# A mixture-of-experts half: tokens' rows scattered to the sorted order instead of gathered through an inverted permutation

## The edit

Each token's normalized row is kept twice (once a chosen expert), as 130 words: 128 values, the weight, and the number of the row of `y_dram` that its result goes to. Eight indirect scatters by `pos_id` write them to `xg_dram`; blocks are read back from there by plain DMAs, two blocks each. `xg_dram` is first filled from an input that sends unused slots to rows behind the tokens'. ScalarE multiplies block results by the weight when it copies them out of PSUM, an indirect scatter a block puts them in their tokens' rows of `y_dram`, and one plain DMA loads all of these. The comparisons and the inversion go. All step numbers are new.

```diff
-WEIGHTS_AT = {"band": 4, "exp": 10, "ew": 11, "gate low": 34, "order": 67, "rank": 144, "inverse": 152, "owners": 167}
-LO_AT = [32, 37, 46, 47, 48, 77, 78, 82]
-IN_AT = [112, 120, 126, 127, 142, 143, 147, 148, 155, 156, 166, 247, 255, 257, 276, 277]
-OUT_AT = [131, 136, 146, 150, 161, 162, 163, 246, 249, 253, 259, 260, 266, 267, 280, 281]
-GATHER_AT = [133, 149, 151, 153, 198, 199, 202, 205, 206, 220, 221, 229, 250, 251, 258]
-CHUNK_AT = [165, 170, 175, 186, 197, 207, 222, 227]
-Y_GATHER_AT = [261, 264, 265, 268, 269, 270, 279, 282]
-ROWS_AT = [271, 278]
+WEIGHTS_AT = {"band": 7, "exp": 10, "ew": 12, "gate low": 55, "rank": 141, "order": 149, "owners": 158}
+LO_AT = [30, 31, 63, 70, 71, 167, 168, 173]
+IN_AT = [108, 109, 116, 137, 138, 143, 153, 155, 159, 166, 175, 276, 277, 278, 284, 285]
+OUT_AT = [119, 130, 144, 151, 169, 170, 171, 179, 180, 182, 270, 282, 288, 289, 292, 293]
+SPREAD_AT = [154, 156, 157, 160, 161, 162, 163, 164]
+LOAD_AT = [206, 213, 217, 218, 233, 234, 236, 237]
+BACK_AT = [177, 202, 204, 207, 247, 250, 257, 258, 263, 264, 265, 266, 268, 286, 287]
+CHUNK_AT = [181, 183, 188, 194, 211, 219, 238, 245]
+ROWS_AT = [281]
...
-            def store_xf(b):
-
-                sp.wait_ge(xf_done, TPB * (b + 1))
-                sp.dma_start(xf_dram.rearrange("(t p) d -> p t d", p=P)[:, tok(b - DENSE), :], xf[:, b, :, :]).then_inc(xf_out, 16)
-
-            def store_y(j):
-
-                sp.wait_ge(ys_done, j + 1)
-                sp.dma_start(y_dram[P * j:P * j + P, :], expert_rows(j)).then_inc(y_out, 16)
+            sp.dma_start(xg_dram.rearrange("(p j) d -> p (j d)", p=P), blank_in.rearrange("(p j) d -> p (j d)", p=P))               .then_inc(blank_out, 16)
+
+            def load_chunk(c):
+
+                js = chunk(c)
+                sp.wait_ge(spread_out, 16 * 2 * HT)
+                sp.dma_start(gathered(c), xg_dram[P * js.start:P * js.stop, :].rearrange("(j p) d -> p j d", p=P)) \
+                  .then_inc(ld_chunk[c], 16)
...
+                if step == "rows summed":
+                    sp.wait_ge(y_out, 16 * NB)
+                    sp.dma_start(yg[:, :, :], y_dram[0:2 * HALF, :].rearrange("(p i) d -> p i d", p=P)).then_inc(ld_yg, 16)
+                    sp.wait_ge(rows_done, 1)
...
-            def gather(j):
-
-                pool.wait_ge(xf_out, 16 * (B - DENSE))
-                pool.wait_ge(rowid_done, 2)
-                pool.indirect_dma_start(gathered(j), None, xf_dram[:, :],
-                                        bass.IndirectOffsetOnAxis(row_id[:, j:j + 1], 0)).then_inc(ld_chunk[j // CHUNK], 16)
-
-            def y_gather(t, k):
-
-                pool.wait_ge(y_out, 16 * NB)
-                pool.wait_ge(pos_done, 1)
-                pool.indirect_dma_start(yg[:, k, t, :], None, y_dram[:, :],
-                                        bass.IndirectOffsetOnAxis(pos_id[:, k, t:t + 1], 0)).then_inc(ld_yg[k], 16)
+            def spread(t, k):
+
+                pool.wait_ge(blank_out, 16)
+                pool.wait_ge(ids_done, 1)
+                pool.wait_ge(xf_done, TPB * B)
+                pool.wait_ge(again_done, HT)
+                pool.wait_ge(pw_done, 4)
+                pool.wait_ge(pos_done, 1)
+                pool.indirect_dma_start(xg_dram[:, :], bass.IndirectOffsetOnAxis(pos_id[:, k, t:t + 1], 0),
+                                        xfs[:, t, k, :], None).then_inc(spread_out, 16)
+
+            def back(j):
+
+                pool.wait_ge(ys_done, j + 1)
+                pool.indirect_dma_start(y_dram[:, :],
+                                        bass.IndirectOffsetOnAxis(gathered_row(j)[:, D + 1:D + 2].bitcast(U32), 0),
+                                        expert_rows(j), None).then_inc(y_out, 16)
...
-            def add_rows(k):
-
-                dve.wait_ge(ld_yg[k], 16 * HT)
-                for t in range(HT):
-                    if k:
-                        dve.wait_ge(first_done, t + 1)
-                    dve.scalar_tensor_tensor(out=x[:, HT + t, :], in0=yg[:, k, t, :], scalar=pw[:, 1, k, t:t + 1],
-                                             in1=x[:, HT + t, :], op0=ALU.mult,
-                                             op1=ALU.add).then_inc((first_done, rows_done)[k], 1)
+            def add_rows():
+
+                dve.wait_ge(ld_yg, 16)
+                own = x[:, HT:TILES, :]
+                dve.tensor_tensor(own, own, yg[:, 0:HT, :], ALU.add).then_inc(first_done, 1)
+                dve.wait_ge(first_done, 1)
+                dve.tensor_tensor(own, own, yg[:, HT:2 * HT, :], ALU.add).then_inc(rows_done, 1)
...
             def copy_ys(u):
                 act.wait_ge(by_ready, u + 1)
-                copy(expert_rows(u), bank[BLOCK_Y_BANK][:, 0:D]).then_inc(ys_done, 1)
+                act.activation(expert_rows(u), bank[BLOCK_Y_BANK][:, 0:D], ACT.Copy,
+                               scale=gathered_row(u)[:, D:D + 1]).then_inc(ys_done, 1)
...
+                if step == "xf again" and i >= DENSE:
+                    normalize(3, i, lambda k: xfs[:, TPB * (i - DENSE) + k, 1, 0:D], lambda k: x[:, TPB * i + k, :], again_done)
...
-            def inverse():
-
-                pe.wait_ge(marks_done, 1)
-                for k in range(2):
-                    pe.wait_ge(slot_done, k + 1)
-                    for t in range(HT):
-                        mm = pe.matmul(bank[RANK_BANK][:, T:T + 2 * NB], at_slot[:, k, t, :],
-                                       marks[:, HT * k + t, :, :].rearrange("p a j -> p (a j)"),
-                                       start=(k == 0 and t == 0), stop=(k == 1 and t == HT - 1))
-                mm.then_inc(inverse_ready, 1)
...
             def gathered_transposed(c):
                 js = chunk(c)
-                pe.wait_ge(ld_chunk[c], 16 * len(js))
+                pe.wait_ge(ld_chunk[c], 16)
```

More of the change, by code:

```diff
@@ L61 @@
 CHUNKS = -(-NB // CHUNK)
+ROW = D + 2
 STEP_AT = {
[L67 to L93, removed]
@@ L113 @@
-Y_GATHER_AT = [261, 264, 265, 268, 269, 270, 279, 282]
-ROWS_AT = [271, 278]
+    "emb transposed": (0, 5, 22, 23),
+    "x stats": (1, 2, 8, 17),
+    "emb": (3, 4, 19, 33),
+    "keys and values": (6, 9, 29, 32),
+    "key maximum": (11, 15, 40, 41),
+    "query": (13, 18, 43, 44),
+    "ek and ekv transposed": (14, 36, 49, 51),
+    "ekv": (16, 21, 46, 47),
+    "aft": (20, 38, 56, 61),
+    "emb + bo": (25, 27, 34, 35),
+    "x + beta": (26, 28, 52, 101),
+    "attention": (37, 54, 72, 78),
@@ new lines @@
+    "y": (39, 48, 68, 69),
+    "z1 stats": (45, 53, 77, 81),
+    "n1": (50, 60, 79, 85),
+    "a": (59, 65, 84, 93),
+    "feed forward 0": (64, 75, 94, 95),
+    "feed forward 1": (66, 76, 96, 98),
+    "a + b2": (67, 80, 87, 97),
+    "xf again": (73, 74, 132, 133),
+    "z2 stats": (82, 89, 103, 114),
+    "feed forward 2": (83, 90, 100, 107),
+    "z2 times gamma": (86, 91, 104, 122),
+    "x1": (88, 92, 113, 123),
+    "xf": (99, 102, 118, 125),
+    "xf transposed": (105, 106, 126, 128),
@@ new lines @@
+    "xf low": (110, 111, 120, 267),
+    "scores": (115, 134),
+    "top 2": (127, 135),
+    "route": (129, 139),
+    "probs transposed": (136,),
+}
+WEIGHTS_AT = {"band": 7, "exp": 10, "ew": 12, "gate low": 55, "rank": 141, "order": 149, "owners": 158}
+HI_AT = [24, 42, 57, 58, 62, 112, 121, 165]
+LO_AT = [30, 31, 63, 70, 71, 167, 168, 173]
+IN_AT = [108, 109, 116, 137, 138, 143, 153, 155, 159, 166, 175, 276, 277, 278, 284, 285]
+HID_AT = [117, 124, 131, 140, 142, 145, 146, 150, 152, 174, 176, 273, 274, 275, 280, 283]
@@ new lines @@
+OUT_AT = [119, 130, 144, 151, 169, 170, 171, 179, 180, 182, 270, 282, 288, 289, 292, 293]
+SUM_AT = [147, 148, 172, 178, 272, 279, 290, 291]
+SPREAD_AT = [154, 156, 157, 160, 161, 162, 163, 164]
+LOAD_AT = [206, 213, 217, 218, 233, 234, 236, 237]
+BACK_AT = [177, 202, 204, 207, 247, 250, 257, 258, 263, 264, 265, 266, 268, 286, 287]
+CHUNK_AT = [181, 183, 188, 194, 211, 219, 238, 245]
+BLOCK_IN_AT = [184, 185, 190, 191, 197, 203, 210, 215, 223, 228, 231, 241, 246, 252, 256]
+BLOCK_HID_AT = [186, 187, 192, 193, 199, 201, 209, 221, 224, 227, 232, 242, 248, 253, 259]
@@ L115 @@
+BLOCK_T_AT = [189, 195, 198, 205, 212, 216, 222, 226, 230, 239, 243, 249, 254, 260, 262]
+BLOCK_OUT_AT = [196, 200, 208, 214, 220, 225, 229, 235, 240, 244, 251, 255, 261, 269, 271]
+ROWS_AT = [281]
 HID_SLOTS = 4
@@ L127, in steps @@
     for name, ats in (("weights high", HI_AT), ("weights low", LO_AT), ("unit in", IN_AT), ("hidden", HID_AT),
-                      ("unit out", OUT_AT), ("expert sum", SUM_AT), ("gather", GATHER_AT), ("chunk", CHUNK_AT),
+                      ("unit out", OUT_AT), ("expert sum", SUM_AT), ("spread", SPREAD_AT), ("load", LOAD_AT), ("chunk", CHUNK_AT),
                       ("block in", BLOCK_IN_AT), ("block hidden", BLOCK_HID_AT), ("block transposed", BLOCK_T_AT),
                       ("block out", BLOCK_OUT_AT),
-                      ("y gather", Y_GATHER_AT), ("rows summed", ROWS_AT)):
```

(97 more changed lines are left out.)

10 lines of the change are left out of this document (removed).

## The program it belongs to

```python
scores = jnp.einsum('btd,ed->bte', x, gate_w)
topk_scores, topk_idx = jax.lax.top_k(scores, TOP_K)          # TOP_K = 2
topk_probs = jax.nn.softmax(topk_scores, axis=-1)
total_probs = jnp.sum(one_hot(topk_idx, E) * topk_probs[..., None], axis=-2)
h12 = jnp.einsum('btd,ehd->bteh', x, w12)                      # E 8, d 128, 2H 512
h1, h2 = (h12[..., :H], h12[..., H:])
expert_out = jnp.einsum('bteh,edh->bted', jax.nn.silu(h1) * h2, w3)
y = jnp.sum(total_probs[..., None] * expert_out, axis=-2)
...
x = x + jnp.tanh(g_xattn[0]) * _L0_xattn_ref(_layernorm(x), ctx_1024, ...)
x = x + jnp.tanh(g_ffn[0]) * _L0_ffn_ref(_layernorm(x), w12, w3, gate_w)
```

## Where the time went without the edit

| what | value |
|---|---|
| time, median of 3 (lowest to highest) | 122.13 us (122.01 to 122.18) |
| the profiled execution's own time, and its span | 122.23 us, 120.5 us |
| TensorE busy in the span | 108.8 us (90%) |
| VectorE, ScalarE, GpSimd busy | 83.3, 61.9, 49.1 us |
| TensorE busy from 20 to 40 us, from 40 to 70 us | 18.98 us, 29.96 us |
| TensorE busy from 70 to 80 us | 8.32 us |
| TensorE waited for gathered rows (L1148), in total, longest | 1.7 us in 3 waits, 0.8 us |
| first of the ranks' products (L1113) | 62.16 us |
| last product of the last block starts, its group's length | 100.85 us, 0.71 us |
| products of a unit in (L987, L988, L989), start to start | 0.23 us, six to a unit |
| last output store issued | 118.37 us |

### Profiler output for the unedited kernel

One profiled execution on the slowest core, in us unless ns is written; L12 is line 12 of the kernel. 1 busy time (PEld: TensorE's weight loads), 2 busy tenths in 40 slices (PEclk: granted clock), 3 DMA queues, 4 the chain that ended last, 5 costly groups with the idle time before them and its releaser, 6 DMA issues.

```text
span 120.5 us, 2049 instructions
## 1 busy us (share of the span) xinstructions
PE 108.8 (90%) x588; PEld 85.5 (71%) x588; DVE 83.3 (69%) x285; ACT 61.9 (51%) x154; POOL 49.1 (41%) x64
## 2 busy tenths in 40 slices
PE   5689799996999999999999998699999987999960
PEld 5577578983999779886768554478888865574640
DVE  0879899988966856997889986833435220629982
ACT  0254769949955689437241125347768662130400
POOL 1449145999424422420000077677710000377600
PEclk9999999999999999999999999999999999999997
DMA  3899992000000000002029812113894111012114
GB/s 102 241 292 288 377 421 120 5 0 3 0 0 0 0 5 0 0 0 90 0 71 308 317 33 68 44 59 77 85 60 95 44 45 50 22 48 61 44 24 174
DMA packets 8075, 11.06 MB, mean 92 GB/s; under 512 B 1416, under 2 KB 5512, under 8 KB 8064
## 3 DMA queue, kind: packets, MB, share of 16 engines
q1 hardware_dynamic: 6464, 8.87, 21.7%
q0 software_dynamic: 736, 1.51, 8.2%
q10 hardware_dynamic: 864, 0.56, 1.7%
HBM read 9.14 MB, written 1.79 MB: 91 GB/s over the span
## 4 chain that ended last, share of the span: by engine, by line
issue 29%; PE 28%; POOL 18%; DMA 11%; DVE 6%; SPq 3%; ACT 2%; POOLq 1%
POOL hr L433 9%; PE bank L1062 6%; PE bank L1076 6%; DMA ex<-experts_in 6%; POOL ex_lo L418 4%; POOL yg L440 3%; DMA cx<-ctx_in 3%; PE bank L987 3%; PE bank L989 3%; PE bank L988 3%; DMA yg<-y_dram,pos_id 2%; POOL x L425 2%; PE bank L1074 2%; PE bank L1226 1%; ACT n L833 1%
## 5 line engine op out<-in xcount | busy, mean ns | idle before, releaser
L433 POOL DMA_INDIRECT hr<-xf_dram,row_id x15 | 14.5, 964 | 19.6 <-DVE row_id L683 15.4
L925 ACT ACTIVATE hid<-bank 128x512 f32<-128x512 f32 (+1 forms) x17 | 9.6, 571 | 19.8 <-PE bank L989 13.6
L412 POOL TENSOR_TENSOR rstd<-ve,mhalf 128x2 f32<-128x2 f32 x16 | 11.0, 693 | 18.7 <-DVE ve L502 18.4
L1226 PE MATMUL bank<-hid,ex 128*128 128x512 f32 (+1 forms) x36 | 15.4, 549 | 0.3 <-DVE hid L724 0.3
L440 POOL DMA_INDIRECT yg<-y_dram,pos_id x8 | 7.6, 950 | 18.4 <-DMA y_dram<-ys 16.3
L724 DVE TENSOR_TENSOR hid<-hid,bank 128x512 f32<-128x512 f32 (+1 forms) x17 | 10.9, 652 | 5.5 <-PE bank L989 3.7
L987 PE MATMUL bank<-xfT_hi,ex_hi 128*128 128x512 f32 x32 | 14.4, 451 | 0.0
L706 DVE TENSOR_TENSOR bhid<-bhid,bank 128x256 f32<-128x256 f32 x15 | 6.3, 421 | 9.3 <-ACT bhid L904 9.1
L989 PE MATMUL bank<-xfT_hi,ex_lo 128*128 128x512 f32 x32 | 12.6, 393 | 0.0
L988 PE MATMUL bank<-xfT_lo,ex_hi 128*128 128x512 f32 x32 | 12.5, 391 | 0.0
L418 POOL TENSOR_TENSOR ex_lo<-ex,ex_hi 128x512 fp32r<-128x512 f32 x8 | 10.0, 1270 | 5.6 <-ACT ex_hi L822 5.6
(11 more groups left out here) (146 smaller groups left out, 247.8 us busy)
## 6 DMA issues: line engine op xcount, KB each, us to landing
ex<-experts_in SPq DMA_DIRECT2D x4, 768.0 KB, 9.2
pall<-p_dram SPq DMA_DIRECT2D x8, 256.0 KB, 4.8
x<-x_in SPq DMA_DIRECT2D x4, 128.0 KB, 3.0
cx<-ctx_in SPq DMA_DIRECT2D x4, 128.0 KB, 3.6
w<-w_in SPq DMA_DIRECT2D x2, 256.0 KB, 4.2
y_dram<-kv SPq DMA_DIRECT2D x8, 64.0 KB, 2.4
y_dram<-ys SPq DMA_DIRECT2D x7, 64.0 KB, 1.5
wa<-wa_in SPq DMA_DIRECT2D x1, 256.0 KB, 3.7
```

The source lines that it names most:

```text
L412: pool.tensor_tensor(rstd[:, norm, tok(b)], ve[:, norm, tok(b)], mhalf[:, :], ALU.pow).then_inc(rstd_done[norm], 1)
L433: pool.indirect_dma_start(gathered(j), None, xf_dram[:, :], bass.IndirectOffsetOnAxis(row_id[:, j:j + 1], 0)).then_inc(ld_chunk[j // CHUNK ...
L1226: mm = pe.matmul(y_bank(v, i)[:, tokens], ex[:, v, cut], hid[:, u % HID_SLOTS, tokens], start=(c == 0), stop=(c == ECH - 1))
```

## Measured

| | before | changed |
|---|---|---|
| median of 6 runs each, same chips (lowest to highest) | 122.21 us (122.01 to 122.57) | 124.10 us (123.82 to 124.77) |
| profiled execution: its own time, its span | 122.23 us, 120.5 us | 123.82 us, 122.1 us |
| TensorE busy | 108.8 us | 107.7 us |
| first unit of the experts starts on TensorE | 48.94 us | 49.26 us |
| first product of the first block starts | 75.97 us | 81.67 us |

A forecast was written before the change was run, and what follows sets the result against it. The prediction took TensorE to bound the kernel, busy nearly without a gap from 20 to 116 us. It summed 122.1 + 1.4 (middle) - 0.9 (end) = 122.6 us, 8 times in 10 between 120.6 and 124.5 us.

The forecast's parts named there:

- Places, scatters and landing: Ahead of the blocks: scatters from about 64 us, issue ends near 74.3, landing and read about 2 us each, block near 78.5.
- The wait for the split: TensorE's eleventh unit, ready by about 72.3 us, waits 3.4 us for the first late weight split on GpSimd, about 75.7 us.
- The middle as a whole: TensorE ends about 1.4 us later, from the split's wait against the gathered-row waits that go and the inversion.
- 1.7 us of waits for gathered rows: TensorE's soft place from 70 to 80 us: its 1.7 us of waiting for gathered rows goes.
- 0.3 us for the inversion: TensorE's work hardly changes: the inversion, which goes, costs about 0.3 us.
- The end: Tail behind the last block: the eight late gathers go, VectorE's last expert product need not wait, about 0.9 us given back.
- The other way out: First 60 us: new order closes 1.0 us idle, halves the middle wait, about 120.7 us; faster by over 0.2%: chance 0.33.

## Looking back

### Why the prediction was right in direction and too small

The prediction was 122.6 us, 8 times in 10 between 120.6 and 124.5 us: 1.4 us lost in the middle, 0.9 us given back at the end. The measured 124.1 us is inside that range, near its upper end.

**The main cause.** The changed kernel took 124.1 us against 122.2 us because three of the weight splits on GpSimd stand behind the eight scatters, where one stops TensorE and together they stop VectorE. With these three splits left out and all else kept, the kernel took 122.06 us (ratio to before 0.9999, interval 0.9972 to 1.0026); with them moved to gaps between 33 and 40 us it took 122.10 us. Both take back the whole 1.9 us. The second of these kernels does all of the work; its ratio to the kernel before is 0.9976, interval 0.9954 to 0.9998. So scattering in place of gathering, with the rest of the new order, is worth at most half a per cent.

**Places, scatters and landing: right.** The prediction had the first scatter near 64 us, the issue done near 74.3 us, landing and read about 2 us each and the first block there near 78.5 us. The first scatter started at 64.01 us, the last ended at 74.13 us; with the splits moved away, it was 2.28 us from the start of the last scatter to the issue of the read and 2.23 us from there to the rows, and TensorE transposed the first rows at 78.41 us.

**The wait for the split: right in cause, too long.** The prediction said that the eleventh unit waits for the first late split until 75.7 us, for 3.4 us. It started at 75.48 us, but TensorE came to it at 73.7 us and not at 72.3 us, so the wait was 1.77 us. Part of the difference is 0.47 us in which it waited for a hidden product. With the low parts of these splits left out, TensorE still waited 0.58 us at this place, for the empty step behind the scatters.

**VectorE's stall beside the splits: not foreseen, 1.0 us.** The prediction counted the splits only as something that TensorE waits for. They also stopped an addition of two SBUF operands on VectorE, for 4.34 us in place of 0.69 us, and with it the hidden products and the next pair of blocks behind it in VectorE's queue, so that TensorE waited another 1.22 us. With this addition alone moved behind those products, the kernel took 123.06 us, 1.0 us less. The Trainium skill, page "SBUF — State Buffer", section "Who interferes with whom", says that a VectorE instruction with two SBUF inputs contends with a GpSimd instruction that reads SBUF. The trace agrees: the sum with both operands in SBUF took 4.34 us, and with the addition moved, products that read PSUM beside the same splits took 0.68 us.

**The middle as a whole: right in sum, by luck in its parts.** The prediction made TensorE 1.4 us later at the end of the blocks: 3.4 us of waiting for the split, less 1.7 us of waits for gathered rows and 0.3 us for the inversion. The profiles give 1.3 us. TensorE's idle time between the first expert unit and the first block was 3.46 us, as much as forecast, but made up of 1.77 us for the split, 1.22 us behind the stalled addition and 0.47 us for another hidden product: the split's wait was priced 1.6 us too high, and the two others, 1.7 us together, at nothing. The 1.7 us of waits for gathered rows did go. What else the prediction left out comes to 0.2 us less: the first expert unit started 0.3 us later, and among the blocks 1.0 us of other waits went (0.86 us of it for a block's rows to be copied from PSUM, a wait that came back behind the blocks with 0.66 us) and 0.5 us of short ones came.

**The end: this is the step that failed.** The prediction gave back 0.9 us, because the last expert's product on VectorE had begun at 116.68 us "though its first half was ready about a microsecond before". No row of the trace showed when that half was ready, and it was not ready then. TensorE ended at 116.74 us before the change. In the kernel with the unit outputs at the end in other places, where VectorE had nothing else to do, that product began as soon as its input was there, and this was only 0.33 us before TensorE's end (0.06 us in the kernel before); the last addition ended 1.3 us behind it, against 1.6 us in the kernel before (118.34 against 116.74 us). The late gathers had thus cost about 0.3 us and not 0.9 us; this is an estimate from the two tails. What there was to gain was spent: the first unit behind the last block waited 0.66 us for that block's rows to be copied from PSUM, and behind the blocks the changed kernel took 0.35 us more than before, with the same products counted on both sides. The sum fell short by this term: 1.3 + 0.3 = 1.6 us of added span in place of 1.4 - 0.9 = 0.5 us. The medians differ by 1.9 us; the 0.3 us between the two are within the spread of single runs (123.82 to 124.77 us).

**The other way out.** The prediction's strongest case for faster was that the new order of the first 60 us closes the 1.0 us of idle time between 20 and 40 us. About a quarter of it closed: TensorE was busy for 19.25 us there against 18.98 us. But the first expert unit started at 49.26 us against 48.94 us, so nothing of this reached the experts.

**What stays open.** In the profiles of the changed kernel and of all its variants the first expert unit started between 49.26 and 49.97 us, always later than the 48.94 us of the one profile before. TensorE's busy time in the first 20 us says nothing on this: it was 14.70 us in the changed kernel and 16.14 us in a variant that is equal to it up to there, against 16.18 us before. Whether the later start is the new order's or comes from the copy that fills `xg_dram` (975 KB, issued at 9.78 us, 13.1 us to landing) was not tried. If it is real, it hides a gain: from the first expert unit to the end of the span the kernel with the splits moved took 70.57 us, against 71.56 us before.

### What to carry to other kernels

When work is put at the front of an engine's queue, look at what stands behind it, at who waits for that, and at what it will now run beside: three subtractions on GpSimd behind eight scatters cost half their price through an addition on VectorE that the prediction had not linked to them. Place GpSimd operations that read SBUF beside stretches in which VectorE reads PSUM; moving the same operations forward by some 38 us took back the whole loss. And before a late operation at the end is counted as a loss, find out from the end of its other input when it could have started at all.

### What the runs showed of the hardware that was not expected

- One VectorE addition with both operands in SBUF waited for three GpSimd subtractions in a row: 4.34 us, with the splits running from 74.15 to 77.88 us, although its record begins 0.04 us before theirs. While GpSimd was issuing the eight indirect scatters, from 64.0 to 74.1 us, additions of the same form took 0.69 us (at 67.49 and 68.82 us).
- With the splits moved forward, a tiny operation with one operand in SBUF was held up too: both late ones end within 0.03 us of the split beside them. Timeline of that kernel, around its splits at 35.97 and 38.01 us; the first row is the same operation beside no split:

```profile
34.98 0.17 DVE L513 TENSOR_SCALAR ve<-mv 128x2 f32<-128x2 f32 x1
...
36.77 0.51 DVE L513 TENSOR_SCALAR ve<-mv 128x2 f32<-128x2 f32 x1
...
38.62 0.69 DVE L513 TENSOR_SCALAR ve<-mv 128x2 f32<-128x2 f32 x1
```

- The scaled copy of a block's rows out of PSUM on ScalarE (the scale is a column in SBUF) took 0.37 us where the plain copy had taken 0.28 us. The views of the tile `ys` give it, plain copy of before first, scaled copy of the changed kernel second (duration in ns, lowest, median, highest):

```profile
L822 ACT ACTIVATE ys<-bank x7: 277/277/279, 93.3 to 101.6; 128x128 f32<-128x128 f32 x7
```

```profile
L903 ACT ACTIVATE ys<-bank,hr x7: 367/368/370, 98.0 to 106.3; 128x128 f32<-128x128 f32 x7
```
